# A GNN layer: one gather tile of every four halves is fetched by 128 row DMAs instead of one indirect DMA

### What does this kernel compute?

```python
h = jnp.maximum(_layernorm(x, axis=-1), 0.0)
# the GNN layer on h:
e = jax.nn.relu(edge_attr @ W1.T + b1)
w = e @ W2.T + b2
msg = w * h[src]
agg = jax.ops.segment_sum(msg, dst, num_segments=x.shape[0])
out = x + jax.nn.relu(h @ Ws.T + bs + agg @ Wn.T + bn)
```

### What does the change do?

In the units 3, 5, ... 23 the last gather tile of the second half (tile 12 of the half), and the last tile of all, are no longer gathered by POOL: 12 tiles. Each of their 128 rows comes by a DMA of its own of 384 B, whose source row is a register loaded from `row_idx`. The programs of SP, ScalarE and DVE are laid out in pairs of units; in each pair SP issues 72 of the rows, in seven groups between its other loads, and ScalarE 56, four in each of 14 turns, after the turn's other work. The rows land in `row_sb`, and one DMA of SP copies it into its place in `gathered` in the next pair. The sizes of the remaining work are the same.

```diff
@@ -44,6 +44,14 @@
 PICKS = PMAX * TILE
 PICKS_LATE = 3
 
+PAIR = 2
+ROW_SLOTS = [(0, 8), (8, 20), (20, 28), (28, 40), (40, 48), (48, 64), (64, 72)]
+ROW_TURNS = {2 + i: (72 + 4 * i, 76 + 4 * i) for i in range(PAIR * UNIT - 2)}
+ROW_J = HTILES - PMAX - 1
+ROW_LAST = TILES - 1 - UNITS * UNIT * BLOCK
+ROW_TILES = [(2 * u + 1) * HTILES + ROW_J for u in range(3, UNITS, PAIR)] + [TILES - 1]
+assert UNITS % PAIR == 1 and max(b for _, b in ROW_TURNS.values()) == TILE and HTILES - PMAX - ROW_J == 1
...
-                each_last = max(0, min(BLOCK, TILES - (UNITS * UNIT + s) * BLOCK))
+                each_last = max(0, min(BLOCK, TILES - 1 - (UNITS * UNIT + s) * BLOCK))
...
+        def unit_of(at):
+            return PAIR * at[0] + 1 + at[1]
+
+        def last_slot(eng, at):
+
+            v, a = at
+            if a == 0 and not known(v):
+                eng.wait_ge(row_copied, 16 * v)
+            else:
+                eng.wait_ge(gathered[UNIT - 1], 16 * v + 16 * (2 + a))
+
+        def rows_free(eng, v):
+
+            eng.wait_ge(row_idx_in, 16 * v + 16)
+            eng.nop(nofuse=True)
+            if known(v):
+                eng.wait_ge(h_out, 32 * len(CHUNKS))
+            else:
+                eng.wait_ge(row_copied, 16 * v)
+            eng.nop(nofuse=True)
+
+        def row_numbers(engine, part):
+            return nc.values_load_multi_w_load_instructions(
+                row_idx[0:1, part[0]:part[1]], engines=[engine], min_val=0, max_val=N - 1,
+                skip_runtime_bounds_check_because="node numbers of the edge list are below N")[1]
+
+        def row_gathers(eng, part, rows):
+
+            for p, r in zip(range(*part), rows):
+                eng.dma_start(row_sb[p:p + 1, :], h_dram[bass.ds(r, 1), :]).then_inc(rows_in, 16)
...
-            def load_half(u, k):
+            def load_half(u, k, at=None, parts=(None, None), first=None):
 
                 h = 2 * u + k
                 load_attr(u, k)
@@ -271,10 +313,28 @@
                     last_tiles = src_rows[bass.ds(h * HTILES + HTILES - PMAX, PMAX), :]
                     sp.dma_start(srcb[k][:, :], last_tiles.rearrange("t e -> (t e)").unsqueeze(0)
                                  .broadcast_to([NP, PICKS])).then_inc(srcb_in[k], 16)
+                if parts[0] is not None:
+                    row_gathers(sp, parts[0], row_numbers(mybir.EngineType.SP, parts[0]))
                 for q in range(HALF):
-                    wait_count(sp, gathered[HALF * k + q], landed(u - 1, HALF * k + q))
+                    if at is not None and HALF * k + q == UNIT - 1:
+                        last_slot(sp, at)
+                    else:
+                        wait_count(sp, gathered[HALF * k + q], landed(u - 1, HALF * k + q))
                     sp.nop(nofuse=True)
                 sp.dma_start(idx_sb[k][:, :], src[h]).then_inc(idx_in[k], 16)
+                if first is not None:
+                    rows_free(sp, first)
+                if parts[1] is not None:
+                    row_gathers(sp, parts[1], row_numbers(mybir.EngineType.SP, parts[1]))
+
+            def deliver(v, k, j):
+
+                u = PAIR * v + 1
+                sp.wait_ge(rows_in, 16 * TILE * v)
+                sp.nop(nofuse=True)
+                sp.wait_ge(msg_done, HALF * (2 * u + k - 1))
+                sp.nop(nofuse=True)
+                sp.dma_start(g_sb[k][:, j, :], row_sb[:, :]).then_inc(row_copied, 16)
...
-            with sp.Fori(1, UNITS - 1) as u:
+
+            def pair(v):
+                u = unit_of((v, 0))
                 transpose(u, 1)
-                load_half(u + 1, 0)
+                if not known(v):
+                    deliver(v, 1, ROW_J)
+                sp.dma_start(row_idx[:, :], row_src[:, bass.ds(TILE * v, TILE)]).then_inc(row_idx_in, 16)
+                load_half(u + 1, 0, (v, 0), (None, ROW_SLOTS[0]), first=v)
                 transpose(u + 1, 0)
-                load_half(u + 1, 1)
-            transpose(UNITS - 1, 1)
-            load_half(UNITS, 0)
-            load_attr(UNITS, 1)
-            transpose(UNITS, 0)
+                load_half(u + 1, 1, (v, 0), ROW_SLOTS[1:3])
+                transpose(u + 1, 1)
+                load_half(u + 2, 0, (v, 1), ROW_SLOTS[3:5])
+                transpose(u + 2, 0)
+                load_half(u + 2, 1, (v, 1), ROW_SLOTS[5:7])
+
+            pair(0)
+            with sp.Fori(1, UNITS // PAIR) as v:
+                pair(v)
+            deliver(UNITS // PAIR, 0, ROW_LAST)
+            sp.wait_ge(srcb_in[1], 16 * (UNITS + 1))
+            sp.wait_ge(idx_in[1], 16 * (UNITS + 1))
...
-            with pool.Fori(1, UNITS) as u:
+            with pool.Fori(1, 1 + PAIR) as u:
                 gather(u, 0, HTILES - PEG[0])
                 gather(u, 1, HTILES - PEG[1])
-            gather(UNITS, 0, TILES - UNITS * UNIT * BLOCK)
+            with pool.Fori(1 + PAIR, UNITS, PAIR) as u:
+                gather(u, 0, HTILES - PEG[0])
+                gather(u, 1, HTILES - PEG[1] - 1)
+                gather(u + 1, 0, HTILES - PEG[0])
+                gather(u + 1, 1, HTILES - PEG[1])
+            gather(UNITS, 0, TILES - UNITS * UNIT * BLOCK - 1)
...
-            def turn(u, s, last=False):
+            def turn(u, s, last=False, part=None):
 
 
                 k, q = s // HALF, s % HALF
                 early = known(u) and u == 0 and s < HALF
+                if part is not None:
+                    rows = row_numbers(mybir.EngineType.Activation, part)
                 if early:
                     node_evacuate(2 * s)
                 relu(u, s)
@@ -457,6 +536,8 @@
                     own_copy(u - 1)
                 if s == STORE_S and not (known(u) and u == 0):
                     store(u - 1)
+                if part is not None:
+                    row_gathers(act, part, rows)
 
             for k in range(2):
                 attr_hi(0, k)
@@ -472,9 +553,17 @@
                 turn(0, s)
             act.wait_ge(node_sb, NODE_TASKS)
             act.wait_ge(own_rows, 1)
-            with act.Fori(1, UNITS) as u:
-                for s in range(UNIT):
-                    turn(u, s)
+
+            def pair(v):
+                u = unit_of((v, 0))
+                for i in range(PAIR * UNIT):
+                    if i == min(ROW_TURNS):
+                        rows_free(act, v)
+                    turn(u + i // UNIT, i % UNIT, part=ROW_TURNS.get(i))
+
+            pair(0)
+            with act.Fori(1, UNITS // PAIR) as v:
+                pair(v)
...
-            def message(u, s):
+            def message(u, s, pos=None):
                 b, k, q = UNIT * u + s, s // HALF, s % HALF
                 dve.wait_ge(l2_done, b + 1)
-                dve.wait_ge(gathered[s], landed(u, s))
+                if pos is not None and s == UNIT - 1:
+                    last_slot(dve, pos)
+                else:
+                    dve.wait_ge(gathered[s], landed(u, s))
+                if known(u) and u == UNITS and s == ROW_LAST // BLOCK:
+                    dve.wait_ge(row_copied, 16 * len(ROW_TILES))
...
-            with dve.Fori(1, UNITS) as u:
-                for s in range(UNIT):
-                    turn(u, s)
+
+            def pair(n):
+                for a in range(PAIR):
+                    for s in range(UNIT):
+                        turn(unit_of((n, a)), s, pos=(n, a))
+
+            pair(0)
+            with dve.Fori(1, UNITS // PAIR) as n:
+                pair(n)
             for s in range(REST):
-                turn(UNITS, s, last=True)
+                turn(UNITS, s, last=True, pos=(UNITS // PAIR, 0))
...
-        "src_rows": padded(src, 0).reshape(TPAD, TILE),
+        "src_half": by_half(src, 0, 1),
+        "src_rows": np.concatenate([src_rows, np.zeros((HTILES, TILE), src_rows.dtype)]),
+        "row_src": src_rows[ROW_TILES].reshape(1, -1),
```

More of the change, by code:

```diff
@@ L78, in peg_reuse, with gnn_layer @@
     return next(d for d in range(1, at) if order[at - d] == order[at])
-def gnn_layer(nc, x, src, src_rows, dst, attr, attr_rows, w1, w1_part, b1, w2, ws, wn, out):
+def gnn_layer(nc, x, src, src_rows, row_src, dst, attr, attr_rows, w1, w1_part, b1, w2, ws, wn, out):
     fp32, bf16, fp16, i32 = (mybir.dt.float32, mybir.dt.bfloat16, mybir.dt.float16, mybir.dt.int32)
@@ L157, in gnn_layer @@
         stackT = [sb(f"stackT{k}", [KP, HTILES, TILE], bf16) for k in range(2)]
+        row_idx = sb("row_idx", [1, TILE], i32)
+        row_sb = sb("row_sb", [P, D])
         g_sb = [sb(f"gathered{k}", [P, HTILES, D]) for k in range(2)]
@@ L197, in gnn_layer @@
         gathered = [sem(f"gathered_in{s}") for s in range(UNIT)]
+        row_idx_in, rows_in, row_copied = sem("row_idx_in"), sem("rows_in"), sem("row_copied")
         l1_done, relu_done, l2_done, msg_done = (
@@ L788, in aggregate, with turn @@
                 v.tensor_tensor(win, win, ps_ag[0:D, 0:WIN], ALU.add).then_inc(agg_done, 1)
-            def turn(u, s, last=False):
+            def turn(u, s, last=False, pos=None):
```

(11 more changed lines are left out.)

### What does the profiler show before the change?

The page is one execution under the profiler, slowest core; times in us unless marked ns, Lnnn a source line. Parts: engine busy times, 40 slices in busy tenths (PEclk is TensorE's granted clock), DMA queues, the critical chain, the costliest instruction groups (busy, mean ns, idle before and its releaser), DMA issues.

```text
span 865.6 us, 23247 instructions
## 1 busy us (share of the span) xinstructions
PE 786.8 (91%) x7240; PEld 713.2 (82%) x7240; DVE 568.9 (66%) x2283; ACT 228.8 (26%) x355; POOL 643.8 (74%) x675
## 2 busy tenths in 40 slices
PE   0679999999999999999999999999999999999997
PEld 0568888888888888888888888888888888888886
DVE  7566666666666666666666666666666666666664
ACT  3622222222222222222222222222222222222221
POOL 4777777777777777777777777777777777777774
PEclk9999999999999999999999999999999999999998
DMA  7633543533443544443443453453353353354351
GB/s 200 116 77 79 110 91 81 114 86 81 103 97 81 103 97 83 96 103 81 95 107 81 89 110 81 84 116 81 81 118 83 81 113 85 81 112 89 81 109 31
DMA packets 156666, 81.96 MB, mean 95 GB/s; under 512 B 132326, under 2 KB 145232, under 8 KB 156654
## 3 DMA queue, kind: packets, MB, share of 16 engines
q1 hardware_dynamic: 132446, 48.24, 25.3%
q0 software_dynamic: 21088, 32.43, 18.8%
q10 hardware_dynamic: 3120, 1.15, 0.5%
HBM read 52.63 MB, written 2.40 MB: 64 GB/s over the span
## 4 chain that ended last, share of the span: by engine, by line
PE 64%; DVE 11%; POOL 10%; issue 10%; DVEq 3%; DMA 2%; ACT 1%; POOLq 0%; SPq 0%
PE ps_g L567 37%; PE ps_l L540 15%; POOL gathered L349 10%; PE ps_ag L552 7%; DVE pick L747 6%; PE ps_l L529 3%; DVEq L781 2%; DVE gathered L768 1%; DVE nat_r L720 1%; DMA stackT<-stack 1%; PE ps_l L521 1%; DMA x_sb<-x_in 0%; DVE msg L760 0%; DMA gathered<-h_rows,idx 0%; PE ps_l L519 0%
## 5 line engine op out<-in xcount | busy, mean ns | idle before, releaser
L349 POOL DMA_INDIRECT gathered<-h_rows,idx x659 | 635.0, 964 | 205.9 <-issue 200.2
L567 PE MATMUL ps_g<-h_part,pick 125*128 125x288 bf16 x3675 | 674.1, 286 | 39.3 <-DVE pick L747 39.3
L567 PEld LDWEIGHTS ps_g<-h_part,pick 125*128 125x128 bf16 x3675 | 354.6, 115 | 61.5 <-issue 46.9
L540 PE MATMUL ps_l<-w_sb,relu 97*128 97x96 f32 x1616 | 291.3, 264 | 0.0
L540 PEld LDWEIGHTS ps_l<-w_sb,relu 97*128 97x128 f32 x1616 | 267.1, 193 | 20.9
L747 DVE TENSOR_SCALAR pick<-srcx 125x384 bf16<-125x384 f16 x1250 | 264.6, 276 | 11.0 <-issue 10.4
L760 DVE TENSOR_TENSOR msg<-ps_l,gathered 128x384 f32<-128x384 f32 x202 | 112.3, 556 | 213.1 <-PE ps_l L540 206.5
L552 PEld LDWEIGHTS ps_ag<-hot,msg 128*96 128x96 f32 x1616 | 230.5, 165 | 25.2 <-DVE msg L760 2.8
L424 ACT ACTIVATE relu<-ps_l 96x512 f32<-96x512 f32 x202 | 119.7, 593 | 412.0 <-PE ps_l L529 410.7
L552 PE MATMUL ps_ag<-hot,msg 128*96 128x32 f32 x1616 | 225.2, 222 | 3.1 <-DVE aggT L788 2.9
L529 PE MATMUL ps_l<-stackT,w_s 122*96 122x512 bf16 x202 | 78.3, 388 | 5.9 <-DMA stackT<-stack 5.3
(11 more groups left out here) (71 smaller groups left out, 115.4 us busy)
## 6 DMA issues: line engine op xcount, KB each, us to landing
gathered<-h_rows,idx POOLq DMA_INDIRECT x659, 2.5
srcb<-src_rows SPq DMA_DIRECT2D x50, 187.5 KB
nat<-attr_half SPq DMA_DIRECT2D x52, 136.0 KB
out_rows<-fin_sb ACTq DMA_DIRECT2D x24, 46.9 KB
x_sb<-x_in SPq DMA_DIRECT2D x1, 1050.0 KB
idx<-src_half SPq DMA_DIRECT2D x51, 8.0 KB, 1.7
stackT<-stack SPq DMA_TRANSPOSE x51
x_sb<-x_in SPq DMA_DIRECT2D x2, 336.0 KB
```

The costliest lines, as they stand in the source:

```text
L349: pool.indirect_dma_start(g_sb[k][:, j, :], None, h_dram[:, :], bass.IndirectOffsetOnAxis(ap=idx_sb[k][:, j:j + 1], axis=0)).then_inc(gath ...
L540: last = mm(ps_l2[s % 2][:, j * D:(j + 1) * D], r_sb[s % 2][:, j * TILE:(j + 1) * TILE], w2_sb[:, :], start=True, stop=True)
L567: last = mm(ps[:, 0:NPARTS * D], pick[k][:, c, at * TILE:(at + 1) * TILE], h_part[:, c].rearrange("p n f -> p (n f)"), start=(c == 0), sto ...
```

### How fast was the old version?

| what | us |
|---|---|
| median of 3 runs (lowest, highest) | 867.66 (867.23, 867.81) |
| the profiled execution: its own time, its span | 867.51, 865.6 |
| PE busy (share of the span) | 786.8 (91%) |
| POOL busy | 643.8 (74%) |
| DVE busy | 568.9 (66%) |
| ScalarE busy | 228.8 (26%) |
| SP waiting for gathers to land, 146 times | 357.3 |
| SP waiting for DVE's last piece of the stack, 49 times | 216.4 |
| DMA engines, mean rate | 95 GB/s |

### Faster or slower?

Slower: a run takes 3.8% more time than it did.

| | before | after |
|---|---|---|
| median of 4 runs (lowest, highest), us | 867.73 (867.23, 868.41) | 901.92 (897.42, 902.45) |
| the profiled execution, its time and its span | 867.51, 865.6 | 902.07, 900.2 |
| mean granted clock of TensorE | 0.996 | 0.972 |
| a pair of units, mean of 10.5 pairs, from the starts of the messages 24 and 192 | 65.5 us | 68.7 us |

The ratio is 1.038 (95% interval 1.035 to 1.042): slower, by 34 us.

What follows compares the result with a forecast made beforehand. The prediction took PE, at 32.70 us a unit, and the picks to bound the loop, with POOL last only at the end. 867.7 - 2.2 us of tail = 865.5 us; it predicted 865.7 us, range 864.6 to 870.5.

Steps and rivals of the forecast that it cites:

- POOL loses 15 us of work, and none of that is on the path in the loop: Loop: 12 gathers at 1.25 us leave POOL, 15.0 us, off the path since PE keeps 32.70 us a unit.
- the tail: End of the kernel, where POOL comes last: the last gather lands at 857.91, the last message starts at 858.00.
- The end gives 2.2 us: End: layer-2 matmuls end at 855.74, so the last message could start at 855.8 rather than 858.00, 2.2 us earlier.
- A row costs 0.5 us of SP or ScalarE: Row DMAs, 72 on SP and 56 on ScalarE a pair: at 0.5 us each, 36 and 28 us more.
- Both engines have room on average, so the rows cost nothing: SP waits some 574 us and ScalarE is 26% busy, so both have room; the sum gives rows no cost.
- The strongest way to the other side: Rows cost 0.8 us or more, SP's transposes and attribute loads come late, DVE and picks wait: 879 us; slower 0.25.
- the 0.3 us forecast for this way: Loop, if SP is late: a loss of 0.3 us in each of 46 halves, less the tail's 2.2 us, gives 879 us.
- The range, 864.6 to 870.5 us: Whole kernel: range around the predicted 865.7 us, with 0.47 for faster, 0.28 for the same, 0.25 for slower.

Runs made afterwards that it cites:

- the run with groups of four and five: Changed kernel with ScalarE's wait and its 56 rows moved from turns 2 to 15 to turns 4 to 15, in fours and fives: 892.65 us, ratio 1.016.

### Why was the prediction wrong?

**The main cause, shown.** In each pair of units ScalarE waits, ahead of the relu of turn 2 (the third of the pair's 16 blocks), for the DMA that copies the last pair's tile out of `row_sb`, because its own row DMAs may not overwrite that tile before. ScalarE runs its program in order, so the relu, which needs none of this, is held too, 9.5 us behind the one before, and PE stands still for 1.9 to 2.9 us in each pair from the third on. The standstill and the lower clock behind it cost PE 41 us (next paragraph). Three runs, on two other chips and each measured against the kernel before on its own, show it from both sides. With the wait and ScalarE's rows two turns later and all 1536 row DMAs kept, the kernel took 882.75 us, a ratio of 1.007 (1.004 to 1.010) in place of 1.038. With every row DMA taken out but the wait one turn earlier, so that a relu was held about 11 us behind the one before, it took 915.13 us, 1.045 (1.040 to 1.049), on the same chip. With no row DMA and the wait where the change has it, 861.68 us, 0.981: there the copy came in time. The Trainium skill, PSUM — Partial Sum Buffer, section Engine vs sequencer instructions, says that the queues of ScalarE, VectorE and GpSimd are strictly first in, first out; the trace agrees, with the relu 8.88 us idle for a copy that it doesn't read.

**Where the 34.6 us of span come from.** PE waits 24.9 us for relus, where it had no such wait in the loop, and is busy 802.9 us instead of 786.8, 16.1 us more with the same 7240 matmuls; against that it waits 9.3 us less for the picks. That makes 31.7 us; the rest lies in smaller waits, such as those ahead of the message matmuls (7.0 us against 3.1). The 16.1 us go with the clock: between 200 and 850 us it stood at the lower level eight times, 34 us in all. In three stretches of 3 us around one pause the granted clock was full, then 0.58, then 0.85 (windows of the changed kernel: busy us of PE, PEld, DVE, ACT and POOL, then the clock, the DMA share and GB/s):
```profile
276.00:279.00 3.00, 1.27 (x12) 0.82 (x10) 1.61 (x9) 0.28 (x1) 2.24 (x3) 1.00 0.56 149
279.00:282.00 3.00, 2.64 (x13) 2.26 (x14) 0.00 (x0) 1.48 (x4) 2.39 (x3) 0.58 0.38 91
282.00:285.00 3.00, 3.00 (x26) 2.71 (x25) 2.15 (x8) 1.23 (x2) 2.09 (x4) 0.85 0.16 33
```
PE stood idle from about 277.3 to 279.4, and then a part of its matmuls ran at the lower level, 1.2 GHz instead of 2.4. So the pauses cost about two thirds of their length again (16.1 on 24.9 us).

Point by point:

- *POOL loses 15 us of work, and none of that is on the path in the loop.* Right in the first half: POOL issued 12 gathers less and now waits 41.0 us for messages. The second half doesn't hold. A gather's 964 ns and 0.30 us of issue (200.2 us over 659) make 1.27 us, not 1.25, so 26 of them take about 33 us, no less than PE's unit of 32.7 us, and POOL was level with PE, as the waits in the kernel before say too: POOL waited 0.3 us in all for messages, and DVE 23.1 us for gathers. Where nothing held the relu, a unit of the changed kernel took 32.4 us. On another chip the same layout took 872.01 us with all gathers on POOL and 861.68 us with 12 less and no rows fetched, of which only about 1 us was the tail. So on that chip the loop gained by the 12 gathers, which the forecast left out; how much it gained on the first chip is not shown, as the pauses cover it.
- *The end gives 2.2 us.* Right as a mechanism, not realized. Without row DMAs the last message came 1.57 us behind the one before it, in place of 2.67 us. With them it waited 3.08 us for the last copied tile, whose rows ScalarE and SP had only just issued.
- *A row costs 0.5 us of SP or ScalarE.* A little high: SP issued 8 rows in 3.2 us, 0.41 us each, and the loads of the numbers took 0.59 us for four on ScalarE, 0.72 us for eight on SP.
- *Both engines have room on average, so the rows cost nothing.* This is the step that failed. It compared sums, SP's 574 us of waiting and ScalarE's 26%, put the new waits at nothing, and didn't ask what stands behind each of them in program order; the held relu cost PE 24.9 us of waiting and 16.1 us of slower matmuls. The wait was in the diff. A part of its price was to be had from the kernel before: relus stand about 4 us apart there, and the copy has to follow a transpose that SP issues only when DVE has finished the stack. The 3.35 us that then pass until it has landed are known from the changed kernel.
- *The strongest way to the other side: SP late, transposes and attribute loads late, 879 us.* SP was late (it waits 127 us for gathers and the stack in place of 574), and its lateness did reach PE, but through the copy and the held relu, at 0.41 us a row and not at 0.8, with 2.45 us more at SP's jump back. With the wait out of the way a pair still took 1.4 us more than without rows (66.6 against 65.2 us, on two chips), 0.35 us a half, near the 0.3 us forecast for this way. ScalarE waited up to 5.7 us for an attribute load there, but PE also waited for relus behind eight row DMAs in one turn of ScalarE, so this mechanism is not shown alone. In the changed kernel no such loss is seen in the units between the pauses (32.4 us).
- *The range, 864.6 to 870.5 us.* Too narrow by far: it held only the tail and a small cost of the rows, though a loss of 0.3 us a half was named right above it.

The loops laid out in pairs are not the cause by themselves. With that layout alone, and all gathers on POOL, the ratio was 0.990 (0.986 to 0.993), though DVE paused 2.0 to 2.7 us at ten jumps back. SP's pause of 2.45 us at its jump back came only with the row code in its loop, and it is a part of the copy's delay. The run with ScalarE's wait two turns later (1.007) has the same ten pauses of SP, so without the early wait they cost no more than that run lost. Why the run with the layout alone was faster than the kernel before on its chip stays open, since no trace of the kernel before was taken there.

### What carries over to other kernels?

Before work is moved to an engine with idle time, list each wait that comes with it and what stands behind that wait in the engine's order; here one wait in front of a relu, on an engine that was 26% busy, made PE stand still for 2.4 us in each pair. Put such a wait behind the work that others need, or as late as the new work allows, and check every semaphore that it names, since taking one releaser away may only uncover the next. Where PE is full, a pause can cost more than its length: here two thirds more, taken over all of them, for the lower clock behind most. And where two engines are level, add up the pace of both with the same care: here 0.02 us a gather hid that POOL, too, set the pace of the loop.

### What did the runs show of the hardware?

- A load of registers from SBUF (TENSOR_LOAD) costs by how it is cut. On ScalarE four row numbers at a place that is a multiple of four took 0.59 us (median of 168); in the run with groups of four and five, most at other places, the median was 1.40 us and the longest 3.60 us. There the place counts: loads of four took 0.50 and 0.62 us from the numbers 72 and 100 on, but 1.20 and 2.77 us from 86 and 114 on (medians of 12). Loads of five took 0.83 us from a multiple of four on (76 and 104) and 1.4 to 3.3 us from other places; why two of the places were twice as slow as the rest stays open. The Trainium skill, DMA: Bandwidth & Descriptors, section Latency and other measured facts, puts the floor of a `tensor_load` at about 600 ns; the loads of four agree at 0.59 us, the first of each pair at 0.49 us lies below it.
- A small copy within SBUF (48 KB) took 3.35 us from its issue to the release of ScalarE. The relus of the kernel before stand about 4 us apart, so one such copy is most of a turn.
- The pauses of PE don't cost alike. In the profiled execution with the relu held and no rows the clock fell to the lower level after four of twelve pauses of at most 2.9 us, in that of the changed kernel after eight of ten of 1.9 to 2.9 us. Executions of one kernel differ in this: the first of these kernels ran at a mean clock of 0.987 in 904.23 us and at 0.964 to 0.970 in 912 to 917 us.
- In the changed kernel DVE's loop of two units paused about 2.1 us at the jump back ten times (20.6 us in all) and SP's about 2.45 us ten times; the trace of the kernel before, whose loops hold one unit, has one such pause of DVE (2.51 us) and none of SP. PE waited at most 0.5 us for DVE behind one of DVE's.
